# Routed experts: rows loaded in 32-channel pieces and turned in 32x32 blocks on VectorE

## The chip, the cores and the metric

The kernel runs on one NeuronCore of one Trainium2 chip. The metric is the device time of one execution in microseconds, as the median of several runs. A profiled execution has a span (first to last instruction) and a time of its own, which is a little longer than the span.

## What is computed

One layer on 32 sequences of 256 tokens with 128 channels, all in fp32: an RWKV-like attention, a layer norm, then a mixture of experts with a second layer norm. Only the routed experts matter here. Of 16 experts each of the 8,192 tokens goes to the two with the highest logits:

```
logits = x_flat @ router_w + expert_bias
top_vals, top_idx = top_k(logits, 2);  weights = softmax(top_vals)
for e in range(16):
    y_e = relu(x_flat @ w1[e] + b1[e]) @ w2[e] + b2[e]      # 128 -> 512 -> 128
    routed_out += comb[:, e:e+1] * y_e                      # comb: the weights, 0 where not chosen
```

## The kernel before

The attention and the router run first, in a pipeline over 16 units of 512 tokens. While that goes on, POOL scatters each token's row, once per chosen expert, into a DRAM tensor `dispatched_rows`, sorted by expert. A row is 132 floats (`ROW`): 128 channels, the weight (`AT_W`), the row's destination (`AT_DEST`) and two unused.

The routed stage then runs over 80 tiles (`ETILES`) of 256 rows (`ST`), each of one expert; `tile_ri` holds the first row of each tile and `tile_ei` its expert. The engines run loops of their own and meet at semaphores:

- **SP** (`load_rows`, line 288): one DMA per tile puts 256 rows into one of eight buffers (`RING`), as `row_in[i]` of 128 partitions x 2 x 132. Tiles go in pairs: SP waits until the scatters of the pair that used the two buffers before have landed (`e_back`), then for each tile reads its first row into a register (line 287) and issues the DMA. Both DMAs of a pair raise one semaphore `e_rows_in`, and whoever waits, waits for both. The first eight loads are written out ahead of the loop and need no `e_back`.
- **PE**: `e_turn` (line 595) transposes the two 128x128 halves of a tile into PSUM by a matmul with the identity, two tiles ahead; `e_up` (line 604) multiplies by w1 into four blocks of 128x256; `e_down` (line 615) multiplies by w2. In the loop PE does turn(j+2), up(j+1), down(j).
- **DVE**: `e_xT` (line 1274) copies the turned tile from PSUM to `xTe`, one of two buffers; `e_w1` (line 1281) copies the expert's w1 into a ring of four; `e_y` (line 1287) adds the bias to the down product. After up(j) it does xT(j+2), w1(j+3), y(j).
- **ACT**: `e_hid` (line 846) applies bias and relu; `e_weigh` (line 854) multiplies each row by its weight, which it reads from `row_in`.
- **POOL** (line 981): two indirect DMAs per tile scatter the 256 weighted rows into `expert_results`, by the destinations in `row_in`; their landing raises `e_back`.

After the stage the results are read back, summed with the shared expert's output, normed and stored.

Of the kernel before, what the change touches and what calls it, by code (L numbers as in the profile page):

```python
# [6 lines left out]
SEQS, T, C = 32, 256, 128  # L7
# [18 lines left out]
ST = 256  # L26
SUB = ST // 128
RING = 8
W_RING = 4
# [29 lines left out]
def build(nc, hidden, hidden_t, mats_dram, cols_dram, masks_dram, w1_dram, w2_dram, b2_dram, out):  # L59
# [8 lines left out]
    with ctx:  # L68
# [114 lines left out]
        row_in = [r[:, i * SUB:(i + 1) * SUB, :] for r in (rows[0][0], rows[1][0], rows[1][1], rows[0][1]) for i in range(2)]  # L183
# [46 lines left out]
        def _(sp):  # L230
# [51 lines left out]
            def load_rows(j, i):  # L282
                if not (isinstance(j, int) and j < RING):
                    sp.wait_ge(sem(f"e_back{i // 2}"), (j - i) * (2 * SUB * 16 // RING))
                for t in range(2):
                    sp.nop(nofuse=True)
                    r = sp.value_load(tile_ri[0:1, bass.ds(j + t, 1)], min_val=0, max_val=EXPERTS * CAP)
                    sp.dma_start(row_in[i + t], rows_dram[bass.ds(r, ST), :].rearrange("(s p) c -> p s c", p=128)).then_inc(sem(f"e_rows_in{i // 2}"), 16)
# [26 lines left out]
        def _(pe):  # L315
# [276 lines left out]
            def e_turn(j, i):  # L592
                pe.wait_ge(sem(f"e_rows_in{i // 2}"), (j - i) * (32 // RING) + 32)
                for s in range(SUB):
                    last = nc.tensor.transpose(psP[i % 2][:, s * 128:(s + 1) * 128], row_in[i][:, s, 0:C], mat("ident"))  # L595
                last.then_inc(sem("e_turn_ps"))

# [21 lines left out]
            e_turn(0, 0)  # L619
            e_turn(1, 1)  # L620
            e_up(0, 0)
            with pe.Fori(0, ETILES // RING - 1) as ring:
                for i in range(RING):
                    e_turn(pe.snap(ring * RING + (i + 2)), (i + 2) % RING)
                    e_up(pe.snap(ring * RING + (i + 1)), (i + 1) % RING)
                    e_down(pe.snap(ring * RING + i), i)
            for j in range(ETILES - RING, ETILES):
                if j + 2 < ETILES:
                    e_turn(j + 2, (j + 2) % RING)
                if j + 1 < ETILES:  # L630
                    e_up(j + 1, (j + 1) % RING)
                e_down(j, j % RING)
# [16 lines left out]
        def _(act):  # L649
# [200 lines left out]
            def e_weigh(j, i):  # L850
                p = i % 2
                act.wait_ge(sem("e_y"), j + 1)
                for s in range(SUB):
                    last = A(yw[i][:, s, :], ye[p][:, s, :], ACT.Copy, scale=row_in[i][:, s, AT_W:AT_W + 1])  # L854
                last.then_inc(sem("e_yw"))
# [28 lines left out]
        def _(pool):  # L884
# [91 lines left out]
            with pool.Fori(0, ETILES // RING) as ring:  # L976
                for i in range(RING):
                    pool.wait_ge(sem("e_yw"), ring * RING + (i + 1))
                    pool.nop(nofuse=True)
                    for s in range(SUB):  # L980
                        G.indirect_dma_start(back_dram[:, :], bass.IndirectOffsetOnAxis(row_in[i][:, s, AT_DEST:AT_DEST + 1].bitcast(u32), 0),  # L981
# [16 lines left out]
        def _(dve):  # L998
# [273 lines left out]
            def e_xT(j, p):  # L1272
                dve.wait_ge(sem("e_turn_ps"), j + 1)
                V.tensor_copy(xTe[p], psP[p][:, 0:ST]).then_inc(sem("e_xT"))  # L1274
# [20 lines left out]
            with dve.Fori(0, ETILES // W_RING - 1) as quad:  # L1295
                for i in range(W_RING):
                    dve.wait_ge(sem("e_up_ps"), quad * W_RING + (i + 1))
                    e_xT(dve.snap(quad * W_RING + (i + 2)), i % 2)
                    e_w1(dve.snap(quad * W_RING + (i + 3)), (i + 3) % W_RING)
                    e_y(dve.snap(quad * W_RING + i), i % 2)  # L1300
            for j in range(ETILES - W_RING, ETILES):
                if j + 2 < ETILES:
                    dve.wait_ge(sem("e_up_ps"), j + 1)
                    e_xT(j + 2, j % 2)
# [110 lines left out]
```

## Time and profile before

| | us |
|---|---|
| median of 3 runs (range) | 920.1 (919.25 to 928.51) |
| profiled execution, its own time | 918.65 |
| its span | 916.8 |
| PE busy in the span | 806.0 |
| POOL, ACT, DVE busy | 554.7, 488.2, 484.5 |

Instructions that only issue DMAs, compute registers or wait are not counted as busy, so SP has no row in the table. PE is TensorE's matmuls, PEld its weight loads, which overlap with them. DMA shares are means over 16 DMA engines. A group of matmuls in fp32 shows two records for each matmul of the code in some lines. "q1" is the DMA queue of SP, "q0" that of POOL.

### The profile page before, as it was taken

Reading aid. Unit: us, or ns where it says so; the run is one execution under the profiler, and the core shown is the slowest. Engines: PE = TensorE matmul, PEld = TensorE weight load, DVE = VectorE, ACT = ScalarE, POOL = GpSimd, SP = SyncE. Lnnn points to the kernel's source line nnn. Section 1 sums busy time; section 2 is a strip of 40 time slices with the busy share of each in tenths; the row PEclk is TensorE's granted clock in tenths of the full one; section 3 lists DMA queues with packets and bytes.
Section 4 is the critical chain, followed back from the end, with each engine's and each line's share of the span. In section 5 each row is a group of like instructions: output and inputs, shape, how many; then the busy total and the mean of one; then the engine's idle time right before and its main releaser. Section 6 shows DMA issues by size and latency. Waiting matters only on the chain.

```text
span 916.8 us, 24239 instructions
## 1 busy us (share of the span) xinstructions
PE 806.0 (88%) x8068; PEld 585.4 (64%) x8069; DVE 484.5 (53%) x1464; ACT 488.2 (53%) x1153; POOL 554.7 (61%) x695
## 2 busy tenths in 40 slices
PE   4778989899998999999987768999999999999492
PEld 1345556555564565555645537999999999999441
DVE  2446877667767776677675532333333333233166
ACT  2245656555645565556553323565666556555337
POOL 5345577777867777778677561555555554555444
PEclk9888999989989989899899858999999999999886
DMA  4001101211121012111110712222222222222294
GB/s 160 13 25 42 35 28 57 63 41 39 57 63 54 26 54 66 33 47 55 51 40 24 256 47 56 71 71 66 70 67 67 63 69 67 55 65 59 68 345 138
DMA packets 70388, 63.44 MB, mean 69 GB/s; under 512 B 8066, under 2 KB 61704, under 8 KB 70176
## 3 DMA queue, kind: packets, MB, share of 16 engines
q1 hardware_dynamic: 60816, 44.99, 17.1%
q0 software_dynamic: 9216, 17.07, 5.8%
q8 instruction: 52, 0.85, 0.4%
q14 instruction: 32, 0.26, 0.1%
q10 hardware_dynamic: 272, 0.26, 0.1%
HBM read 38.75 MB, written 25.63 MB: 70 GB/s over the span
## 4 chain that ended last, share of the span: by engine, by line
PE 46%; POOL 13%; issue 8%; another core or an unknown queue 8%; DVE 4%; ACT 3%; DMA 3%; DVEq 2%; POOLq 0%; SPq 0%; ACTq 0%
PE psB L604 12%; PE psO L615 12%; POOL w_ring L937 6%; PE psO L540 5%; POOL dispatched_rows L957 3%; PE psP L331 2%; PE psB L442 2%; PE psB L484 2%; POOL K L926 2%; PE psP L595 2%; PE psB L474 1%; PE psP L412 1%; PE psO L496 1%; ACT w_sb L875 1%
## 5 line engine op out<-in xcount | busy, mean ns | idle before, releaser
L981 POOL DMA_INDIRECT expert_results<-yw_all,rows x160 | 157.9, 987 | 155.5 <-ACT yw_all L854 126.9
L615 PEld LDWEIGHTS psO<-w_sb,hide 128*128 128x128 f32 x1280 | 155.2, 192 | 5.6 <-issue 1.7
L615 PE MATMUL psO<-w_sb,hide 128*128 x1280 | 156.2, 275 | 0.7 <-ACT hide L846 0.7
L846 ACT ACTIVATE hide<-psB,w_ring 128x256 f32<-128x256 f32 x320 | 125.0, 473 | 56.9 <-PE psB L604 54.2
L604 PE MATMUL psB<-x1T,w_ring 128*128 128x256 f32 x640 | 153.3, 383 | 0.2 <-DVE x1T L1274 0.2
L957 POOL DMA_INDIRECT dispatched_rows<-rows,slot x128 | 126.8, 991 | 41.0 <-issue 32.2
L604 PEld LDWEIGHTS psB<-x1T,w_ring 128*128 128x128 f32 x640 | 116.6, 192 | 13.3 <-issue 0.6
L1287 DVE TENSOR_TENSOR K<-psO,b_sb 128x256 f32<-128x256 f32 x80 | 34.0, 425 | 169.0 <-PE psO L615 133.3
L937 POOL TENSOR_TENSOR w_ring<-w_ring,tot 128x128 f32<-128x128 f32 (+2 forms) x160 | 122.3, 785 | 0.0
L854 ACT ACTIVATE yw_all<-K,rows 128x128 f32<-128x128 f32 x160 | 55.5, 394 | 79.4 <-issue 48.4
L924 POOL TENSOR_TENSOR tot<-tot 128x128 f32<-128x128 f32 (+4 forms) x80 | 22.1, 276 | 119.3 <-ACT tot L708 57.4
L1025 DVE SCALAR_TENSOR_TENSOR psP<-psP,cols,delta 128x512 f32<-128x512 f32 x80 | 57.2, 752 | 56.5 <-PE psP L331 56.2
L540 PE MATMUL psO<-x1T,mats 128*128 128x512 f32 x128 | 75.5, 674 | 3.9 <-issue 2.0
L547 PE MATMUL psO<-mats,hide 128*128 128x128 f32 x512 | 69.9, 295 | 2.6 <-issue 1.7
L547 PEld LDWEIGHTS psO<-mats,hide 128*128 128x128 f32 x512 | 64.3, 205 | 8.7 <-issue 4.1
L809 ACT ACTIVATE hide<-psO,cols 128x512 f32<-128x512 f32 x64 | 43.7, 683 | 30.9 <-PE psO L540 28.1
L1036 DVE TENSOR_TENSOR mixed<-psP,hT 128x512 f32<-128x512 f32 x80 | 52.0, 683 | 0.4
L1281 DVE COPY w_ring<-w_sb 128x516 f32 x80 | 34.4, 429 | 32.5 <-issue 32.5
L442 PEld LDWEIGHTS psB<-w_ring,K 64*32 64x32 f32 x2048 | 21.0, 114 | 44.5 <-issue 43.6
L944 POOL TENSOR_TENSOR o_rstd<-o_var,minus_half 128x16 f32<-128x16 f32 x16 | 46.9, 2930 | 0.4 <-issue 0.4
L331 PE MATMUL psP<-adapt1a,mats 32*128 32x512 f32 x128 | 39.3, 690 | 5.8 <-ACT adapt1a L665 4.7
L442 PE MATMUL psB<-w_ring,K 64*32 64x64 f32 x2048 | 31.7, 237 | 13.4 <-POOL w_ring L937 13.3
(175 smaller groups left out, 1328.8 us busy)
## 6 DMA issues: line engine op xcount, KB each, us to landing
rows<-dispatched_rows SPq DMA_DIRECT2D x80, 132.0 KB
w_sb<-expert_results SPq DMA_DIRECT2D x8, 1024.0 KB, 11.0
h_res<-in_hidden SPq DMA_DIRECT2D x16, 256.0 KB
out<-w_sb SPq DMA_DIRECT2D x16, 256.0 KB, 2.3
hT<-in_hidden_t SPq DMA_DIRECT2D x15, 256.0 KB, 4.4
w_sb<-in_w SPq DMA_DIRECT2D x14, 256.0 KB
expert_results<-yw_all,rows POOLq DMA_INDIRECT x160
dispatched_rows<-pad_rows SPq DMA_DIRECT2D x17, 132.0 KB
```

Of the source, the lines that this page charges most:

```text
L331: mm(ps, w, a, start=True, stop=True, **kw).then_inc(sem(f"mix_ps{n}"))
L442: last = mm(to, k, r, start=True, stop=True, tile_position=(64 * b, 32 * c4))
L540: mm(O1, mat("shared_w1")[:, c * 128:(c + 1) * 128], x1T[u % 2][:, :], start=True, stop=True).then_inc(sem(f"hid_ps{c}"))
L547: last = mm(O1[:, j * 128:(j + 1) * 128], hid[:, c, j * 128:(j + 1) * 128], mat("shared_w2")[:, c * 128:(c + 1) * 128], start=(c == 0), st ...
L604: last = mm(up_ps(p)[:, c // 2, (c % 2) * ST:(c % 2 + 1) * ST], w1b[i % W_RING][:, c * 128:(c + 1) * 128], xTe[p], start=True, stop=True)
L615: last = mm(psO[:, p, s * 128:(s + 1) * 128], hide[p][:, c, s * 128:(s + 1) * 128], w2_sb[:, bass.ds(e, 1), c, :].rearrange("p e c -> p (e ...
L846: last = A(hide[p][:, c, :], psB[:, 2 * p + c // 2, (c % 2) * ST:(c % 2 + 1) * ST], ACT.Relu, bias=w1b[i % W_RING][:, HIDDEN + c:HIDDEN + ...
L854: last = A(yw[i][:, s, :], ye[p][:, s, :], ACT.Copy, scale=row_in[i][:, s, AT_W:AT_W + 1])
L937: last = G.tensor_tensor(r, r, l, ALU.mult)
L957: G.indirect_dma_start(rows_dram[:, :], bass.IndirectOffsetOnAxis(slot[u % 2][:, j, k:k + 1], 0), rows[k][u % 2][:, j, :], None).then_inc( ...
L981: G.indirect_dma_start(back_dram[:, :], bass.IndirectOffsetOnAxis(row_in[i][:, s, AT_DEST:AT_DEST + 1].bitcast(u32), 0), yw[i][:, s, :], N ...
L1025: V.scalar_tensor_tensor(ps, ps, col(f"x_bias{n}"), delta[:, :, :], ALU.add, ALU.mult).then_inc(sem(f"mul{n}"))
```

## The change

Each tile's load becomes five DMAs: four for 32 channels each, which land on 32 partitions as `row_block` (partition 32q+p, block b, channel c holds row 32b+p's channel 32q+c), and one for the last four columns of each row, which lands as `row_ends` in the old arrangement. DVE transposes `row_block` in 32x32 blocks, which leaves the channel on the partition and the row along the free axis: `xTe` as before. PE's `e_turn` and its semaphore go. `e_xT` waits for the rows itself, and picks one of the eight buffers, so that DVE's loop is written out eight tiles deep instead of four. ACT and POOL read weight and destination from `row_ends`.

```diff
--- before.py
+++ after.py
@@ -180,7 +180,10 @@
         yw_all = sb("yw_all", [128, RING, SUB, C])
         tile_ei = sb("tile_ei", [1, ETILES], i32)
         tile_ri = sb("tile_ri", [1, ETILES], i32)
-        row_in = [r[:, i * SUB:(i + 1) * SUB, :] for r in (rows[0][0], rows[1][0], rows[1][1], rows[0][1]) for i in range(2)]
+        row_in = [r[:, i * SUB:(i + 1) * SUB, :].rearrange("p s c -> p (s c)") for r in (rows[0][0], rows[1][0], rows[1][1], rows[0][1]) for i in range(2)]
+        LOADS = C // 32 + 1
+        row_block = [r[:, 0:ST] for r in row_in]
+        row_ends = [r[:, ST:SUB * ROW].rearrange("p (s c) -> p s c", c=ROW - C) for r in row_in]
         xTe = [x1T[0][:, i * ST:(i + 1) * ST] for i in range(2)]
         ye = [K[i].rearrange("p (s c) -> p s c", c=C) for i in range(2)]
         yw = [yw_all[:, i, :, :] for i in range(RING)]
@@ -285,7 +288,10 @@
                 for t in range(2):
                     sp.nop(nofuse=True)
                     r = sp.value_load(tile_ri[0:1, bass.ds(j + t, 1)], min_val=0, max_val=EXPERTS * CAP)
-                    sp.dma_start(row_in[i + t], rows_dram[bass.ds(r, ST), :].rearrange("(s p) c -> p s c", p=128)).then_inc(sem(f"e_rows_in{i // 2}"), 16)
+                    for q in range(C // 32):
+                        sp.dma_start(row_block[i + t][q * 32:(q + 1) * 32, :].rearrange("p (b c) -> p b c", c=32),
+                                     rows_dram[bass.ds(r, ST), q * 32:(q + 1) * 32].rearrange("(b p) c -> p b c", p=32)).then_inc(sem(f"e_rows_in{i // 2}"), 16)
+                    sp.dma_start(row_ends[i + t], rows_dram[bass.ds(r, ST), C:ROW].rearrange("(s p) c -> p s c", p=128)).then_inc(sem(f"e_rows_in{i // 2}"), 16)
             done(sp, "base_out", UNITS - 2)
             for j in range(0, RING, 2):
                 if j == RING - 2:
@@ -589,12 +595,6 @@
             pe.wait_ge(sem("tile_table"), 1)
             up_ps = lambda p: psB[:, 2 * p:2 * p + 2, :]
 
-            def e_turn(j, i):
-                pe.wait_ge(sem(f"e_rows_in{i // 2}"), (j - i) * (32 // RING) + 32)
-                for s in range(SUB):
-                    last = nc.tensor.transpose(psP[i % 2][:, s * 128:(s + 1) * 128], row_in[i][:, s, 0:C], mat("ident"))
-                last.then_inc(sem("e_turn_ps"))
-
             def e_up(j, i):
                 p = i % 2
                 pe.wait_ge(sem("e_xT"), j + 1)
@@ -616,17 +616,12 @@
                                   w2_sb[:, bass.ds(e, 1), c, :].rearrange("p e c -> p (e c)"), start=(c == 0), stop=(c == HC - 1))
                 last.then_inc(sem("e_down_ps"))
 
-            e_turn(0, 0)
-            e_turn(1, 1)
             e_up(0, 0)
             with pe.Fori(0, ETILES // RING - 1) as ring:
                 for i in range(RING):
-                    e_turn(pe.snap(ring * RING + (i + 2)), (i + 2) % RING)
                     e_up(pe.snap(ring * RING + (i + 1)), (i + 1) % RING)
                     e_down(pe.snap(ring * RING + i), i)
             for j in range(ETILES - RING, ETILES):
-                if j + 2 < ETILES:
-                    e_turn(j + 2, (j + 2) % RING)
                 if j + 1 < ETILES:
                     e_up(j + 1, (j + 1) % RING)
                 e_down(j, j % RING)
@@ -851,7 +846,7 @@
                 p = i % 2
                 act.wait_ge(sem("e_y"), j + 1)
                 for s in range(SUB):
-                    last = A(yw[i][:, s, :], ye[p][:, s, :], ACT.Copy, scale=row_in[i][:, s, AT_W:AT_W + 1])
+                    last = A(yw[i][:, s, :], ye[p][:, s, :], ACT.Copy, scale=row_ends[i][:, s, AT_W - C:AT_W - C + 1])
                 last.then_inc(sem("e_yw"))
 
             e_hid(0, 0)
@@ -978,7 +973,7 @@
                     pool.wait_ge(sem("e_yw"), ring * RING + (i + 1))
                     pool.nop(nofuse=True)
                     for s in range(SUB):
-                        G.indirect_dma_start(back_dram[:, :], bass.IndirectOffsetOnAxis(row_in[i][:, s, AT_DEST:AT_DEST + 1].bitcast(u32), 0),
+                        G.indirect_dma_start(back_dram[:, :], bass.IndirectOffsetOnAxis(row_ends[i][:, s, AT_DEST - C:AT_DEST - C + 1].bitcast(u32), 0),
                                              yw[i][:, s, :], None, bounds_check=TRASH - 1, oob_is_err=False).then_inc(sem(f"e_back{i // 2}"), 16)
 
 
@@ -1269,9 +1264,10 @@
             dve.wait_ge(sem("b2_ready"), 1)
 
 
-            def e_xT(j, p):
-                dve.wait_ge(sem("e_turn_ps"), j + 1)
-                V.tensor_copy(xTe[p], psP[p][:, 0:ST]).then_inc(sem("e_xT"))
+            def e_xT(j, i):
+                dve.wait_ge(sem(f"e_rows_in{i // 2}"), (j - i) * (LOADS * 32 // RING) + LOADS * 32)
+                dve.nop(nofuse=True)
+                V.transpose(xTe[i % 2], row_block[i]).then_inc(sem("e_xT"))
 
             def e_w1(j, i):
                 e = dve.value_load(tile_ei[0:1, bass.ds(j, 1)], min_val=0, max_val=EXPERTS - 1)
@@ -1292,16 +1288,16 @@
                 e_w1(j, j)
                 if j < 2:
                     e_xT(j, j)
-            with dve.Fori(0, ETILES // W_RING - 1) as quad:
-                for i in range(W_RING):
-                    dve.wait_ge(sem("e_up_ps"), quad * W_RING + (i + 1))
-                    e_xT(dve.snap(quad * W_RING + (i + 2)), i % 2)
-                    e_w1(dve.snap(quad * W_RING + (i + 3)), (i + 3) % W_RING)
-                    e_y(dve.snap(quad * W_RING + i), i % 2)
-            for j in range(ETILES - W_RING, ETILES):
+            with dve.Fori(0, (ETILES - 1) // RING) as ring:
+                for i in range(RING):
+                    dve.wait_ge(sem("e_up_ps"), ring * RING + (i + 1))
+                    e_xT(dve.snap(ring * RING + (i + 2)), (i + 2) % RING)
+                    e_w1(dve.snap(ring * RING + (i + 3)), (i + 3) % W_RING)
+                    e_y(dve.snap(ring * RING + i), i % 2)
+            for j in range((ETILES - 1) // RING * RING, ETILES):
                 if j + 2 < ETILES:
                     dve.wait_ge(sem("e_up_ps"), j + 1)
-                    e_xT(j + 2, j % 2)
+                    e_xT(j + 2, (j + 2) % RING)
                 if j + 3 < ETILES:
                     e_w1(j + 3, (j + 3) % W_RING)
                 e_y(j, j % 2)
```

## Rows read from the trace of the kernel before

**Rows 1.** Windows view: length; PE, PEld, DVE, ACT, POOL busy us; clock, DMA share.

```profile
600.00:840.00 240.00, 240.00 (x1671) 226.23 (x1670) 76.65 (x190) 142.60 (x383) 126.29 (x128) 1.00 0.25 66
```

**Rows 2.** Timeline, one tile: start us, us, engine, line, operation, count, idle before.

```profile
689.94 1.97 PEld L615 LDWEIGHTS psO<-w_sb,hide 128*128 128x128 f32 x16
...
691.83 0.98 POOL L981 DMA_INDIRECT expert_results<-yw_all,rows  x1 [0.30 <-issue]
691.83 0.26 PEld L595 LDWEIGHTS psP<-mats,rows 128*128 128x128 f32 x2
...
692.05 1.60 PEld L604 LDWEIGHTS psB<-x1T,w_ring 128*128 128x128 f32 x8
...
693.67 1.97 PEld L615 LDWEIGHTS psO<-w_sb,hide 128*128 128x128 f32 x16
...
694.95 1.59 SPq L288 DMA_DIRECT2D rows<-dispatched_rows  x2
```

**Rows 3.** Groups by shape, DVE: line, operation, tiles, shapes, count, busy us, mean ns.

```profile
L1274 DVE COPY x1T<-psP 128x256 f32<-128x256 f32 x80 | 33.4, 418 | 8.6 <-PE psP L595 5.9 <-issue 0.2
...
L1092 DVE STREAM_TRANSPOSE w_sb<-w_sb 128x512 f32<-128x512 f32 x16 | 11.4, 712 | 2.1
L1141 DVE STREAM_TRANSPOSE logits<-logits_T 128x128 f32<-128x128 f32 x16 | 5.0, 312 | 8.9 <-issue 4.8 <-ACT logits_T L799 3.3
```

**Rows 4.** Timeline of SP: first and eighth load, and a pair in the loop.

```profile
552.77 0.39 SPq L288 DMA_DIRECT2D rows<-dispatched_rows  x1
...
560.83 0.38 SPq L288 DMA_DIRECT2D rows<-dispatched_rows  x1
...
605.40 2.02 SPq L288 DMA_DIRECT2D rows<-dispatched_rows  x2
```

**Rows 5.** Source view of lines 287 and 288: ns min/median/max, first and last start.

```profile
L287 SPq FUSED_REGOPS  x152: 2/135/411, 552.3 to 840.7; - x152
L287 SPq TENSOR_LOAD <-tile_ri x80: 3/267/472, 551.8 to 840.4; - x80
L287 SPq SEQ_ASSERT  x80: 3/18/261, 552.5 to 840.9; - x80
...
L288 SPq FUSED_REGOPS  x80: 3/42/529, 552.6 to 840.9; - x80
L288 SPq MOVE rows<-dispatched_rows x80: 3/29/703, 552.7 to 841.0; - x80
L288 SPq DMA_DIRECT2D rows<-dispatched_rows x80: 3/377/705, 552.8 to 841.1; - x80
```

**Rows 6.** Source view of line 615: PE's register work for the down product.

```profile
L615 PEldq FUSED_REGOPS  x320: 46/46/51, 563.0 to 857.5; - x160
```

**Rows 7.** Timeline of SP: loads with fixed addresses; h_res has 512 pieces, cols 128.

```profile
1.16 0.42 SPq L232 DMA_DIRECT2D cols<-in_cols  x1
...
3.05 0.44 SPq L242 DMA_DIRECT2D h_res<-in_hidden  x1
3.53 0.51 SPq L238 DMA_DIRECT2D hT<-in_hidden_t  x1
```

**Rows 8.** DMA view, 600 to 700 us: packets, MB, share of 16 engines.

```profile
q1 hardware_dynamic: 7381, 3.67, 15.2%
q0 software_dynamic: 1728, 3.28, 10.5%
```

**Rows 9.** DMA view, 3.09 to 3.16 us: queue of the 92-byte rows of `cols`.

```profile
q1 hardware_dynamic: 21, 0.00, 22.5%
```

**Rows 10.** Chain that ended last, around the stage's start: start us, us, what.

```profile
553.93 2.16 DMA rows<-dispatched_rows
556.09 0.14 issue
...
557.50 3.75 PE psB L604 x8
```

**Rows 11.** Timeline of PEld: the up product of tile 78, the last but one.

```profile
849.20 1.60 PEld L604 LDWEIGHTS psB<-x1T,w_ring 128*128 128x128 f32 x8
```

## Prediction

> **What bounds the kernel now.** The windows view comes first. From 600 to 840 us, inside the routed stage, PE is busy for 240.00 of 240 us at a granted clock of 1.00, the 2.4 GHz level, and ACT, the next engine, for 142.60 [rows 1]. So in this stage only what leaves PE, or takes PE's place as the bound, changes the end. The timeline of one tile splits PE's work: weight loads for a down product start at 689.94, for the turn at 691.83, for the up product at 692.05, for the next down product at 693.67 [rows 2]. That is 1.89 + 0.22 + 1.62 = 3.73 us a tile, and 80 tiles of it are 298 of the 916.8 us. The other engines have room: DVE is busy for 76.65 of the 240 us [rows 1]. SP, which issues the row loads, is the engine to watch, since busy times leave it out; its own timeline is the third view [rows 4], the source view of its lines the fourth [rows 5], the DMA table the fifth [rows 8].
>
> **What leaves PE and DVE.** The two transposes of a tile go: 80 x 0.22 = 17.6 us, if nothing else binds. On DVE a copy from PSUM of 0.418 us becomes a transpose of 128x256. The trace has such transposes at 128x128, 0.312 us, and at 128x512, 0.712 us; on the line between them 128x256 costs 0.445 us [rows 3]. DVE pays 0.03 us more per tile, inside the two thirds of the stage in which it idles [rows 1]; without that cover it would be 80 x 0.03 = 2 us.
>
> The wait for the rows moves from PE's queue to DVE's. Behind it on DVE stand the copy of the expert's weights for tile j+3 and the addition for tile j; ACT's weighing and POOL's scatter of tile j wait for the latter. PE used to turn tile j+2 before the up product of j+1; now DVE turns it about there, after its addition for j-1, and PE needs it 1.62 + 1.89 = 3.5 us later. I cost the move at nothing while rows arrive as early as they do today. The new slices that ACT and POOL read are still one column by 128 partitions, and DVE's loop only unrolls eight tiles instead of four: nothing.
>
> **What is added on SP.** One load per tile becomes five, each with its own address. Before the loop, SP issues eight loads, the first at 552.77 and the last at 560.83: 8.06 / 7 = 1.15 us a tile, with an issue of 0.38 to 0.39 us in it [rows 4]. The rest is register work: reading the tile's start row (0.267), an integer step (0.135 to 0.15) and an assertion (0.018), once per tile; then an address computation (0.042) and a move (0.029) per DMA [rows 5]. These six sum to 0.88 us, so the gaps between them take 0.27 / 6 = 0.045 us each. A further DMA on the same row costs 0.377 + 0.042 + 0.029 + 3 x 0.045 = 0.58 us if its address is computed anew. That it is, is read from PE: the down product takes eight matmuls at four different offsets from one expert number, and 320 address steps for 80 tiles are four a tile, one per offset [rows 6]. If address and move were shared it would be 0.377 + 0.045 = 0.42. Loads with fixed addresses start 0.48 us apart, at 3.05 and 3.53 [rows 7], between the two. I take 0.58, since five offsets differ.
>
> Does the number of pieces lengthen an issue? The load of 512 pieces at 3.05 us issues in 0.44 us, that of 128 at 1.16 in 0.42 [rows 7]: no. A dearer one, of 0.51 us in the crowded first microseconds [rows 7], is the upper bound of an issue.
>
> In the loop two loads of a pair span 1.59 us [rows 2] or 2.02 us [rows 4] from the first start to the second's end, so 1.2 to 1.6 us between starts; counting the branch I take 1.28 us a tile for one DMA. Five cost 1.28 + 4 x 0.58 = 3.60 us; before the loop 1.15 + 2.32 = 3.47. PE without the turn needs 3.73 - 0.22 = 3.51. **SP becomes the bound, by 0.09 us a tile.**
>
> **What is added on the DMA engines.** A tile's load goes from 256 packets of 528 B (and 16 that signal) to 1,024 of 128 B, 256 of 16 B and 80 that signal: 85 per engine instead of 17. From 600 to 700 us the queue's 7,381 packets took 15.2% of 16 x 100 us, 33 ns each; the scatters' 1,728 packets took 10.5%, 168 us for 27 tiles, 0.39 us per tile and engine [rows 8]. At 33 ns the loads take 85 x 0.033 = 2.8 us, with the scatters 3.2 us of 3.60. From below: 21 packets of the load of 92-byte rows took 22.5% of 16 x 0.07 us, 12 ns each [rows 9], which gives 1.0 + 0.39 = 1.4 us. A 128 B piece is nearer to 92 B than to 528 B, so I take 1.4 us, hidden behind SP; 3.2 us would be hidden too. The Trainium skill says (DMA: Bandwidth & Descriptors, Specifications) that a transfer below 512 B is a read-modify-write and no longer runs at line rate. By it the sum would be that of the third rival below. The 12 ns packets do not show it, but they are few and early, so it keeps a chance.
>
> **Start and end.** The wait covers a pair of tiles, ten DMAs now. Today the pair's second issue at 553.93 lands 2.16 us later, and the first up product starts at 557.50 [rows 10]. Then: last issue at 552.77 + 3.47 + 2.32 = 558.56, landing 560.7, transpose 0.445 with 0.14 us of issue before it [rows 10] and as much taken after it, up product at 561.4: 3.9 us late. At the end SP, reading its first row at 551.8 [rows 5], has done eight tiles at 551.8 + 27.8 = 579.6 and 72 more at 838.8. The last landing is 2.16 - 0.38 us after that, the turn 0.73 us: the up product of tile 78 starts at 841.3. It now starts at 849.20 [rows 11]; what follows it does not change. **Sum: 849.2 - 841.3 = 7.9 us saved.** The profiled execution took 918.65 us, with 1.85 us around its span of 916.8, so it would take 910.8. The median of the runs, 920.1, lies 1.4 us higher; on that footing I say 912. Every 0.1 us of SP time per tile moves the end by 8 us.
>
> **Rivals.** *PE stays the bound*, if SP needs no more than 3.52 us: a load's address or move is shared, or the loop is as quick as the code before it (3.47). Then tile 78's up product starts at 561.4 + (849.2 - 557.5) - 78 x 0.22 = 835.9: 13.3 us saved, 907 on the medians. For it: fixed-address issues 0.48 us apart [rows 7]; against: four address steps for four offsets [rows 6].
>
> *The issue is dearer, and the kernel slower.* The place is SP's issue of each piece. Break-even is where the sum above gives 849.2: 3.60 + 7.9 / 80 = 3.70 us a tile, only 0.02 us more per piece. At 0.51 us an issue (the hT load), five pieces add 5 x 0.13 to 3.60, a tile takes 4.25 us, and the end moves by 80 x 0.65 - 7.9 = 44 us: 964. For it: SP's loop pairs vary by 0.4 us [rows 2, 4]; against: the median issue of these loads is 0.377 [rows 5].
>
> *The packets bind.* With 0.39 us for the scatters, a tile exceeds 3.70 us from (3.70 - 0.39) / 85 = 39 ns a packet. If each short piece were a read and a write, at twice 33 ns, a tile would take 85 x 0.066 + 0.39 = 6.0 us, and 80 x (6.0 - 3.73) + 4 = 186 us come on top: 1,106. Against it stand the 12 ns; for it, that no load of this size and shape is in the trace. The Trainium skill's rule on short transfers (DMA: Bandwidth & Descriptors, Specifications) is one that would bring this.
>
> *The ring of eight buffers.* The loads at 694.95 follow the scatter at 691.83 [rows 2], the second of a tile whose down product began a period before 689.94, at 686.21; an up product starts 1.62 us before the down product behind it. So from the up product of a pair's first tile to the first issue into the buffers of the pair before it pass 1.62 + 694.95 - 686.21 = 10.4 us. Ten issues 2.32 + 1.3 + 2.32 = 5.9, landing 2.16, turn 0.73: 19.2 us, for which three pairs at 3.60 give 21.6. It binds only if landing takes 2.4 us longer, as in the rival before, with which it is counted.
>
> **How the numbers follow.** SP bound at 3.56 to 3.69 us: 0.45, own range 908 to 919. PE bound: 0.20, 905 to 908. Dearer issues: 0.25, 920 to 965. Packets: 0.10, 960 and beyond. A change of 1%, 9.2 us, is about what a measurement here can tell from none. Faster by more: PE's case and the part of SP's below 3.585 us a tile, 0.20 + 0.20 = 0.40. Slower by more: dearer issues beyond 3.81 us and the packets, 0.15 + 0.10 = 0.25. Between: 0.35. The range 904 to 940 leaves out the dearer issues beyond 3.95 us (0.10) and the packets (0.10).
>
> **What the profile would show.** PE's rows of the turn and its weight loads gone, a tile's up and down products 3.51 us if never starved; if SP binds, PE idles before the up product with the rows' DMA or the new transpose as releaser, near 0.1 us a tile, mostly before a pair's first tile, and SP's five issues stand about 0.58 us apart with no wait for the scatters left. The transpose takes 0.445 us. q1 has 1,360 packets a tile; a mean well under 33 ns refutes the packets, over 39 ns proves them. Issues above 0.40 us would prove me wrong upward; only one address step for five loads, downward.

## The result, and the profile after

The changed kernel takes 953.4 us (median; 946.8 to 959.9) where the kernel before, run beside it, takes 922.3 (918.1 to 928.5). The ratio is 1.033, 95% interval 1.029 to 1.037: slower by 31 us, where 912 was forecast and 940 was the upper end.

The profiled execution took 956.68 us, with a span of 954.9. First the page of the kernel after: two rows of the chain that ended last (shares by engine, then by line), and two groups of instructions.

```profile
SPq 22%; issue 17%; PE 10%; POOL 5%; DVE 4%; DMA 2%; ACT 2%; another core or an unknown queue 1%; POOLq 0%; DVEq 0%; ACTq 0%
...
L604 PE MATMUL psB<-x1T,w_ring 128*128 128x256 f32 x640 | 156.2, 388 | 47.8 <-DVE x1T L1270 37.6
...
L1270 DVE STREAM_TRANSPOSE x1T<-rows 128x256 f32<-128x256 f32 x80 | 35.2, 440 | 124.9 <-DMA rows<-dispatched_rows 108.0
```

PE now idles 47.8 us ahead of the up products, mostly for DVE's transpose, which itself waits 108.0 us for the rows. SP's sequencer is the largest part of the chain. The windows view answers to [rows 1]:

```profile
600.00:840.00 240.00, 210.25 (x1393) 193.72 (x1392) 73.15 (x174) 127.59 (x350) 114.49 (x116) 1.00 0.35 61
```

PE is busy for 210.25 of 240 us; it was 240.00. Inside the stage the chain of the kernel after, by line, from 640 to 700 us, names what took its place:

```profile
by line: SPq L292 41.1%; issue 36.6%; SPq L290 11.4%; SPq L294 10.8%; SPq L300 0.9%; SPq L289 0.1%
```

Lines 290, 292 and 294 are SP's reading of a tile's first row, the four piece loads, and the load of the last columns. So SP is the bound, as forecast. What was not forecast is how long it takes. SP's instructions in the source view of lines 292 and 294 (ns: min/median/max):

```profile
L292 SPq FUSED_REGOPS  x320: 2/37/719, 559.4 to 883.2; - x160
L292 SPq MOVE rows<-dispatched_rows x320: 3/29/720, 559.4 to 883.9; - x160
L292 SPq DMA_DIRECT2D rows<-dispatched_rows x320: 2/316/996, 559.5 to 883.9; - x160
...
L294 SPq DMA_DIRECT2D rows<-dispatched_rows x80: 3/389/690, 561.5 to 884.7; - x80
```

(`FUSED_REGOPS` is an address step, `MOVE` a register move, `DMA_DIRECT2D` an issue.) The medians are those that the forecast used or better. But a register move, with a median of 29 ns, sometimes takes 720. SP's timeline shows where; first two tiles ahead of the loop, then two inside it:

```profile
562.71 1.81 SPq L292 DMA_DIRECT2D rows<-dispatched_rows  x4
564.71 0.39 SPq L294 DMA_DIRECT2D rows<-dispatched_rows  x1
565.86 1.82 SPq L292 DMA_DIRECT2D rows<-dispatched_rows  x4
...
642.87 2.71 SPq L292 DMA_DIRECT2D rows<-dispatched_rows  x4
645.63 0.66 SPq L294 DMA_DIRECT2D rows<-dispatched_rows  x1
647.78 2.06 SPq L292 DMA_DIRECT2D rows<-dispatched_rows  x4
```

Ahead of the loop a tile's first piece follows that of the tile before by 565.86 - 562.71 = 3.15 us. In the loop the five issues alone spread over 3.42 us (642.87 to 646.29) instead of 2.39, and the next tile starts 4.91 us after this one. POOL's timeline of the same microseconds:

```profile
642.84 0.98 POOL L976 DMA_INDIRECT expert_results<-yw_all,rows  x1 [2.93 <-ACT yw_all L849]
644.12 0.98 POOL L976 DMA_INDIRECT expert_results<-yw_all,rows  x1 [0.30 <-issue]
645.43 0.98 POOL L976 DMA_INDIRECT expert_results<-yw_all,rows  x1 [0.32 <-issue]
646.72 0.98 POOL L976 DMA_INDIRECT expert_results<-yw_all,rows  x1 [0.30 <-issue]
651.22 0.98 POOL L976 DMA_INDIRECT expert_results<-yw_all,rows  x1 [3.52 <-ACT yw_all L849]
```

POOL scatters two tiles in one go, four indirect DMAs 1.29 us apart, and then nothing for 3.52 us. From the start of the second of a row to about 0.9 us past the end of the last, SP advances in steps of 0.70 us, whatever its instruction is. Counted over SP's loop in this trace, waits left out: 176 steps of more than 0.56 us from the start of one instruction to the next. All 176 lie in or reach into such a stretch (a row being scatters whose starts lie less than 1.6 us apart), and the stretches cover 55% of the loop's time. That coincidence is what the experiments below test. The steps can be seen only in a profiled execution, but the executions without the profiler are as long (median 953.4 us beside 956.7), so they are not put down to the profiler.

### The profile page after: what moved, and what is told of

Same layout as the page of the kernel before. It is cut to its first block, busy times and chain, and to the rows that moved or that the text cites. A ratio compares the mean times of both kernels' runs of the same rounds, so it can differ in the third digit from the quotient of the medians.

```text
span 954.9 us, 24816 instructions
## 1 busy us (share of the span) xinstructions
PE 802.0 (84%) x7908; PEld 578.1 (61%) x7909; DVE 490.1 (51%) x1464; ACT 486.2 (51%) x1153; POOL 554.9 (58%) x695
## 4 chain that ended last, share of the span: by engine, by line
SPq 22%; issue 17%; PE 10%; POOL 5%; DVE 4%; DMA 2%; ACT 2%; another core or an unknown queue 1%; POOLq 0%; DVEq 0%; ACTq 0%
SPq L292 14%; SPq L290 4%; SPq L294 3%; POOL dispatched_rows L952 2%; PE psO L546 2%; POOL w_ring L932 2%; PE psB L490 1%; ACT w_sb L870 1%; DVE f_stats L1318 1%; PE psP L337 1%; DMA out<-w_sb 1%; PE psB L448 1%; PE psO L502 1%; PE psP L418 1%
## 5 line engine op out<-in xcount | busy, mean ns | idle before, releaser
L604 PE MATMUL psB<-x1T,w_ring 128*128 128x256 f32 x640 | 156.2, 388 | 47.8 <-DVE x1T L1270 37.6
L1270 DVE STREAM_TRANSPOSE x1T<-rows 128x256 f32<-128x256 f32 x80 | 35.2, 440 | 124.9 <-DMA rows<-dispatched_rows 108.0
L546 PE MATMUL psO<-x1T,mats 128*128 128x512 f32 x128 | 73.5, 657 | 4.0 <-ACT hide L804 2.6
```

What stands on the lines that cost most here:

```text
L546: mm(O1, mat("shared_w1")[:, c * 128:(c + 1) * 128], x1T[u % 2][:, :], start=True, stop=True).then_inc(sem(f"hid_ps{c}"))
L604: last = mm(up_ps(p)[:, c // 2, (c % 2) * ST:(c % 2 + 1) * ST], w1b[i % W_RING][:, c * 128:(c + 1) * 128], xTe[p], start=True, stop=True)
```

## The experiments

The table gives the routed stage's length in each profiled execution: from the first to the last weight load of the up products (its source view), and per tile, as that length less the 1.5 us of the last tile's own loads, over 79. The stage begins up to 17 us later in some executions than in that of before; kernels whose part ahead of the stage is untouched (e5, e11) begin it 5 and 9 us later too, so the start says little of the change (3.3 us of it are the changed kernel's own, reckoned below). The ratio compares kernels run side by side; the only trace of before is of the session of the prediction. Beside the changed kernel before took 922.3 us, beside e1 to e12 930.9 to 932.5, so the microseconds of an expectation are to be read as ratios, and the lengths of two stages compare two sessions.

| | what is changed | up products, us | a tile | ratio to before (95%) |
|---|---|---|---|---|
| before | | 557.5 to 854.1 | 3.74 | 1 |
| after | | 567.5 to 892.4 | 4.09 | 1.033 (1.029 to 1.037) |
| e1 | after, pieces from fixed addresses | 568.6 to 880.7 | 3.93 | 1.015 (1.010 to 1.020) |
| e2 | after, 1,024-byte pieces | 570.5 to 901.0 | 4.17 | 1.044 (1.040 to 1.048) |
| e4 | after, SP's loop written out | 569.8 to 893.4 | 4.08 | 1.032 (1.027 to 1.037) |
| e12 | before, with the five loads | 566.8 to 895.0 | 4.14 | 1.042 (1.035 to 1.049) |
| e3 | before, without PE's turn | 565.4 to 862.9 | 3.75 | 0.991 (0.987 to 0.995) |
| e5 | before, scatters in fours | 562.7 to 872.8 | 3.91 | 1.016 (1.009 to 1.023) |
| e6 | after, plain writes by ACT | 573.7 to 853.7 | 3.53 | 0.986 (0.979 to 0.992) |
| e7 | e3, a tile's scatters kept apart from the next's | 570.9 to 854.4 | 3.57 | 0.982 (0.975 to 0.990) |
| e8 | after, the same | 567.7 to 888.4 | 4.04 | 1.025 (1.017 to 1.032) |
| e9 | after, each scatter kept apart | 571.3 to 857.7 | 3.61 | 0.993 (0.989 to 0.997) |
| e10 | e9, one load moved to ACT | 574.4 to 858.9 | 3.58 | 0.989 (0.985 to 0.993) |
| e11 | before, each scatter kept apart | 566.6 to 863.3 | 3.74 | 0.999 (0.995 to 1.002) |

**First round: which half, and which part of SP's work?** Four runs, before the scatters were suspected. e1 takes the piece loads' addresses from constants (so other rows are loaded than the tile's).

```diff
-    rows_dram[bass.ds(r, ST), q * 32:(q + 1) * 32].rearrange("(b p) c -> p b c", p=32))...
+    rows_dram[(i + t) * ST:(i + t + 1) * ST, q * 32:(q + 1) * 32].rearrange("(b p) c -> p b c", p=32))...
```

> The changed kernel, but the four piece loads of a tile read at fixed addresses (rows 256 i to 256 i + 255 for buffer i), so their rows are not those of the tile; the fifth load, of the row ends, stays at the tile's address, and SP still reads that from the table. Same five DMAs with the same pieces; eight register instructions fewer per tile on SP. The changed kernel took 953.4 us. Theory 1, SP's instruction stream is the bound (each instruction, wherever it stands, shares in the stalls seen in its trace): SP's tile falls from 4.1 us to about 4.1 x 11/19 to 3.3 us, so that PE's 3.51 us binds: 904 to 925 us. Theory 2, the many short pieces hold SP up (1,280 per tile): the same pieces, so 945 to 957 us.

It saves 0.16 us a tile, and SP is no longer the bound: SP itself now waits for buffers. Waits of SP in e1, 580 to 880 us, then the line of DVE's addition among those of all engines, 600 to 840:

```profile
SPq L289 <- DMA expert_results<-yw_all,rows: 30.7, 24, 3.5
```

```profile
DVE K L1283 <- remote: 119.4, 28, 4.6
```

Yet a tile does not fall to PE's 3.51 us: DVE's addition (line 1283) waits 28 times, up to 4.6 us, for something that the trace does not name. A second cost besides SP's. The ratio, 1.015, lies between the two ranges expected.

e2 loads 32 pieces of 1,024 bytes per DMA where there were 256 of 128 (so rows and channels land in other places).

```diff
-    sp.dma_start(row_block[i + t][q * 32:(q + 1) * 32, :].rearrange("p (b c) -> p b c", c=32),
-                 rows_dram[bass.ds(r, ST), q * 32:(q + 1) * 32].rearrange("(b p) c -> p b c", p=32))
+    sp.dma_start(row_block[i + t][q * 32:(q + 1) * 32, :],
+                 rows_dram[bass.ds(r + q * 64, 64), :].rearrange("(p s) c -> p (s c)", s=2)[:, 0:ST])
```

> The changed kernel, but each of the four piece loads brings 32 pieces of 1,024 B (two whole rows, cut) in place of 256 pieces of 128 B: same bytes, same five DMAs, same addresses to compute, 384 pieces per tile instead of 1,280. The rows that DVE turns are then not arranged as the reference needs. Theory 1 (SP's instruction stream): unchanged, 945 to 957 us. Theory 2 (short pieces hold SP up): SP runs at the 3.15 us a tile that its first tiles take in the changed kernel, PE binds at 3.51 us, 904 to 915 us.

No gain: short pieces are not the cause. That it is 1% slower than the changed kernel is not explained by any run.

e4 writes SP's loop out.

```diff
-            with sp.Fori(0, ETILES // RING - 1) as ring:
-                for i in range(0, RING, 2):
-                    load_rows(sp.snap(ring * RING + (i + RING)), i)
+            for j in range(RING, ETILES, 2):
+                load_rows(j, j % RING)
```

> The changed kernel with SP's loop of nine rounds written out as straight code, everything else the same. Theory 3, the loop is what slows SP (the first tiles, in straight code, take 3.15 us each, the loop's 4.14): SP runs at 3.15 us, PE binds, 904 to 912 us. Theories 1 and 2: the stalls stay, 940 to 957 us.

4.08 us a tile against 4.09: the loop is not the cause.

e3 is the other half alone: one load per tile as before, PE's turn gone, DVE transposing the loaded rows in 32x32 blocks (so the rows reach PE in a wrong order).

```diff
-                    for q in range(C // 32):
-                        sp.dma_start(row_block[i + t][q * 32:(q + 1) * 32, :]...
-                    sp.dma_start(row_ends[i + t], ...
+                    sp.dma_start(row_in[i + t].rearrange("p (s c) -> p s c", c=ROW), rows_dram[bass.ds(r, ST), :].rearrange("(s p) c -> p s c", p=128))...
```

> Only the half of the change on PE and DVE: no turn on PE, DVE transposes in 32x32 blocks, but one load of 256 rows x 528 B per tile as in the kernel before, so that what DVE turns is not arranged as the reference needs. All theories: PE binds at 3.51 us a tile, 80 x 0.22 = 17.6 us less than the kernel before (922.3 us), and the start is no later: 903 to 908 us. If it is not faster, the bound lies elsewhere than on SP: DVE's new wait or its transpose.

By the medians (923.7 beside 932.5 us) half of the 17 us that PE gives up arrive; the stage of the traced execution is no shorter than before's. Less than expected. Windows of e3, then its timeline (DVE and PE), with POOL's beside it:

```profile
600.00:640.00 40.00, 40.00 (x277) 37.70 (x277) 13.43 (x33) 24.75 (x67) 21.46 (x22) 1.00 0.26 70
640.00:800.00 160.00, 152.84 (x992) 136.03 (x990) 49.89 (x123) 85.39 (x245) 83.86 (x84) 1.00 0.24 64
```

```profile
680.05 2.05 PE L612 MATMUL psO<-w_sb,hide 128*128 x16
681.94 1.89 PE L601 MATMUL psB<-x1T,w_ring 128*128 128x256 f32 x8
683.66 1.95 PE L612 MATMUL psO<-w_sb,hide 128*128 x16
685.11 0.42 DVE L1280 TENSOR_TENSOR K<-psO,b_sb 128x256 f32<-128x256 f32 x1 [4.49 <-remote]
...
686.03 1.96 PE L601 MATMUL psB<-x1T,w_ring 128*128 128x256 f32 x8 [0.42 <-DVE x1T L1267]
```

```profile
679.17 0.98 POOL L973 DMA_INDIRECT expert_results<-yw_all,rows  x1 [3.04 <-ACT yw_all L846]
680.46 1.01 POOL L973 DMA_INDIRECT expert_results<-yw_all,rows  x1 [0.30 <-issue]
681.77 0.98 POOL L973 DMA_INDIRECT expert_results<-yw_all,rows  x1 [0.30 <-issue]
683.06 0.98 POOL L973 DMA_INDIRECT expert_results<-yw_all,rows  x1 [0.30 <-issue]
```

Until 640 us PE is never idle; then it loses 7.16 of 160 us. The addition at 685.11 needs the down product that starts at 680.05 and ends at 682.10, and should follow it by 0.2 us, as it does in the first tiles; it comes 2.8 us later than that, and so does the record of its semaphore. While additions are on time, up to the 22nd tile, the up products are 3.51 us apart, as expected; from there to tile 61 it is 3.84 on average. The delay ends about 1 us after the last of four scatters in a row. And it feeds itself: the late addition of one tile comes just ahead of the next tile's, so ACT hands POOL two tiles at once, and POOL again has four scatters in a row.

**Second round: is it the scatters?** Two theories now: A, a scatter that follows another without a gap slows SP to steps of 0.70 us and makes PE's completion signals late; B, the stalls belong to the new code or to PE's faster pace. e5 puts the kernel before to the test: POOL waits for both tiles of a pair.

```diff
-                for i in range(RING):
-                    pool.wait_ge(sem("e_yw"), ring * RING + (i + 1))
+                for i in range(0, RING, 2):
+                    pool.wait_ge(sem("e_yw"), ring * RING + (i + 2))
                     ...
+                    for t in range(2):
                         for s in range(SUB):
```

> Kernel before, but POOL waits for the second tile of a pair and then scatters both, so that four indirect DMAs stand in a row instead of two. Theory A (a scatter that follows another without a gap slows SP's instructions to 0.70 us each and makes PE's completion signals late, up to 3 us): VectorE's addition comes 2 to 3 us after the down product from the first tiles on instead of 0.2 us, and the up products' spacing goes from 3.736 to between 3.75 and 3.98 us; ratio to before 1.00 to 1.02. Theory B (the stalls belong to the new code or to PE's faster pace, the scatters have nothing to do with them): POOL is not on the path, additions stay 0.2 us behind, spacing 3.736, ratio 1.000 within 0.003.

POOL's work is unchanged in amount, and the kernel loses 1.6%. Not all of that need be the scatters' rows: buffers come free later too, and PE waits 4.9 us for rows between 600 and 840 us. The test of A is the additions, which are now late from tile 5 on. Waits of DVE and of PE, 600 to 840 us, in e5:

```profile
DVE K L1288 <- remote: 96.7, 23, 7.5
...
PE psP L595 <- DMA rows<-dispatched_rows: 4.9, 4, 3.4
```

and in the kernel before, where those of DVE lie in its last twenty tiles:

```profile
DVE K L1287 <- remote: 23.5, 6, 4.4
```

B falls here: no line of the change is in e5. e6 goes the other way, the changed kernel with no indirect DMA in the stage.

```diff
+                act.wait_ge(sem("e_yw"), j + 1)
+                ...
+                for s in range(SUB):
+                    act.dma_start(back_dram[bass.ds(to + s * 128, 128), :], yw[i][:, s, :]).then_inc(sem(f"e_back{i // 2}"), 16)
...
-            with pool.Fori(0, ETILES // RING) as ring:
-                ... G.indirect_dma_start(back_dram ...
```

> The changed kernel, but the two scatters of a tile are replaced by two plain writes of the same 2 x 128 rows to rows in order, issued by ACT (so the output is not permuted back: the scatter is left out). Theory A: no slow stretches are left on SP, its loop takes what the code ahead of the loop took, 3.15 to 3.25 us a tile, PE is the bound at 3.51 to 3.55 us, some 48 us less than the changed kernel: ratio to before 0.98 to 0.99. Theory B (SP's own instructions, the five loads, or the ring): SP stays at 4.1 us a tile, ratio 1.03.

Both costs are gone at once. e6, windows, then the source view of SP's line 292:

```profile
600.00:840.00 240.00, 240.00 (x1639) 225.84 (x1638) 83.31 (x206) 153.57 (x411) 0.00 (x0) 1.00 0.46 76
```

```profile
L292 SPq FUSED_REGOPS  x320: 37/37/48, 565.5 to 840.7; - x160
L292 SPq MOVE rows<-dispatched_rows x320: 29/29/38, 565.6 to 840.8; - x160
L292 SPq DMA_DIRECT2D rows<-dispatched_rows x320: 316/318/680, 565.6 to 840.8; - x160
```

The move that took up to 720 ns takes at most 38. PE is busy for 240.00 of 240 us. As many bytes are written, so their amount is not the cause. But they go by another engine's queue and to rows in order, where POOL's go to scattered rows: whether it is POOL's making of indirect DMAs or the scattered writes, e6 leaves open. That their timing matters at the same addresses, e9 shows below.

e7 and e8 keep one tile's two scatters apart from the next tile's: POOL also waits for the up product of j+2.

```diff
+                if not isinstance(j, int) or j + 3 <= ETILES:
+                    pool.wait_ge(sem("e_up_ps"), j + 3)
```

> As the run with one load per tile and the 32x32 transposes (PE's turn is left out, so the rows reach PE in a wrong order), but POOL scatters tile j only once the up product of tile j+2 is done, so that two tiles' scatters never stand in a row. Theory A: additions stay 0.2 us behind the down product through the whole stage, spacing of the up products 3.51 instead of 3.815 us, some 24 us less than that run: ratio to before 0.965 to 0.975. Theory B: spacing 3.8, ratio 0.99.

> The changed kernel with the same wait on POOL (tile j is scattered once the up product of j+2 is done). Theory A: additions no longer come late; SP still meets one slow stretch per tile, from the second scatter's start to about 0.6 us past its end, 1.6 us of which each instruction takes 0.7 us: two or three stalls a tile, 3.15 plus 0.6 to 1.2, so 3.75 to 4.15 us a tile; ratio 1.00 to 1.03. Theory B: 4.14, ratio 1.03.

In e7 additions follow the down product by 0.2 us up to tile 59, with scatters in twos, 1.29 us apart and then 2.0 to 2.5, and the up products are 3.51 us apart, as theory A wants. That does not show two in a row to be harmless: here each product ends 0.3 to 0.6 us before the second scatter starts (e12 below has the other case). From tile 60 on rows of three and four come back, and with them the late additions: 3.57 us a tile and 0.982, where A's range ended at 0.975.

The rows come back after a scatter that is late in every run with indirect DMAs. The second of tile 56, otherwise 1.29 us behind the first, starts 3.05 us behind it in before, after, e1 to e5, e7, e8 and e12, and 3.8 to 4.8 us in e9 to e11; what holds POOL there is open. In the kernel before the late additions begin at tile 59. POOL's timeline there:

```profile
776.37 0.98 POOL L981 DMA_INDIRECT expert_results<-yw_all,rows  x1 [1.46 <-ACT yw_all L854]
779.42 1.15 POOL L981 DMA_INDIRECT expert_results<-yw_all,rows  x1 [2.07 <-ACT yw_all L854]
```

e8 decides little. Its wait did not keep the tiles apart: rows of four are still there, and 32 of 80 additions are late by more than 1 us. SP, the bound, still meets scatters in a row: 4.04 us a tile, inside the range of theory A but close to B's 4.14.

**Third round: a gap before every scatter.** e9 makes the second scatter of a tile wait as well, for the down product of j+1.

```diff
                 for s in range(SUB):
+                    if s and (not isinstance(j, int) or j + 2 <= ETILES):
+                        pool.wait_ge(sem("e_down_ps"), j + 2)
```

> The changed kernel, with POOL's two scatters of a tile set apart: the first goes once the up product of j+2 is done, the second once the down product of j+1 is done, so that starts are about 1.95 and 1.56 us apart instead of 1.29 us. Theory A1 (the slow stretch on SP and the late signals of PE begin only where a scatter follows another without a gap): no slow stretch is left, SP takes 3.15 to 3.3 us a tile, PE is the bound at 3.51 to 3.55; 45 us less than the changed kernel, ratio to before 0.975 to 0.99. Theory A2 (any scatter slows SP, with a gap or without): SP meets two slow stretches a tile, 4.0 to 4.2 us, ratio 1.02 to 1.035.

A wait added to POOL, and the changed kernel gets 4% shorter: from 1.033 to 0.993. Timelines of SP and of POOL in e9:

```profile
642.80 2.00 SPq L292 DMA_DIRECT2D rows<-dispatched_rows  x4
644.98 0.39 SPq L294 DMA_DIRECT2D rows<-dispatched_rows  x1
```

```profile
641.37 0.98 POOL L979 DMA_INDIRECT expert_results<-yw_all,rows  x1 [0.75 <-issue]
643.16 0.98 POOL L979 DMA_INDIRECT expert_results<-yw_all,rows  x1 [0.80 <-issue]
644.89 0.98 POOL L979 DMA_INDIRECT expert_results<-yw_all,rows  x1 [0.75 <-issue]
```

Scatters 1.73 to 1.79 us apart, and SP's five issues take 2.57 us instead of 3.42. The up products are 3.51 us apart for the first 54 tiles; the stage as a whole, 3.61, is a little above the range expected. In SP's loop 54 slow steps are left of 176, 24 of them outside any row of scatters. Up to the scatters of tile 48, where the gaps hold, there are 18, against 115 in the changed kernel; the others come later, when scatters draw as close as 1.29 us again. So the gap takes most of the effect away, not all. e10 also moves the load of the last columns to ACT, four tiles ahead.

```diff
-                    sp.dma_start(row_ends[i + t], ...
+            def e_ends(j, i):
+                ...
+                r = act.value_load(tile_ri[0:1, bass.ds(j, 1)], min_val=0, max_val=EXPERTS * CAP)
+                act.dma_start(row_ends[i], rows_dram[bass.ds(r, ST), C:ROW].rearrange("(s p) c -> p s c", p=128)).then_inc(sem(f"e_rows_in{i // 2}"), 16)
```

> As the run with the scatters set apart, and the load of the last four columns of a row is issued by ACT instead of SP, four tiles ahead. By theory A1 it changes nothing, PE is the bound already (ratio 0.975 to 0.99); by A2 SP has four loads instead of five and needs 0.5 us less undisturbed, 0.65 with its share of the stalls: 3.4 to 3.55 us a tile, PE and SP about level, ratio 0.98 to 1.00. ACT has 2.2 us of work a tile and gets about 1.1 more.

Of the versions that compute the whole layer this has the shortest median, 920.5 us beside 931.7 of the kernel before, though not clearly below e9's 922.6. Its ratio lies in the ranges of both forms of the theory, so it does not decide between them. Its windows:

```profile
600.00:770.00 170.00, 170.00 (x1161) 159.94 (x1160) 61.18 (x145) 108.27 (x288) 95.47 (x96) 1.00 0.42 72
770.00:860.00 90.00, 86.63 (x584) 80.36 (x583) 30.65 (x72) 53.18 (x148) 48.23 (x49) 1.00 0.35 58
```

PE is never idle until 770 us; then some scatters come closer together again and PE loses 3.37 us. What brings the rows back there is open; the second scatter of tile 56 starts 4.80 us behind the first here.

> The kernel before, with the two scatters of a tile set apart in the same way. Theory A1: the late additions of its last twenty tiles (up to 2.8 us) go; spacing of the up products 3.732 to the end of the stage: 1 to 3 us less, ratio 0.997 to 1.000. If the wait itself hurts (a scatter later by up to 2 us, and so the buffers), ratio over 1.003.

e11 is the kernel before with e9's gaps: 0.999, within its interval of no change. Its late additions shrink to a few, but PE had hidden most of them.

e12 changes the loads alone: five DMAs a tile, while PE still turns (the pieces as they lie) and DVE still copies.

```diff
-                    last = nc.tensor.transpose(psP[i % 2][:, s * 128:(s + 1) * 128], row_in[i][:, s, 0:C], mat("ident"))
+                    last = nc.tensor.transpose(psP[i % 2][:, s * 128:(s + 1) * 128], row_block[i][:, s * 128:(s + 1) * 128], mat("ident"))
```

> Only the loads are changed: five DMAs a tile into the new arrangement, while PE's transposes and VectorE's copy from PSUM stay as in the kernel before (PE turns the pieces as they lie, so the turn of the rows is left out). Theory A (SP's loop, slowed by POOL's scatters in a row, is what costs the time, whatever PE does): 4.05 to 4.15 us a tile as in the changed kernel, ratio to before 1.025 to 1.035. Rival (the loads alone hide behind PE's 3.73 us, and only with the new wait on VectorE do they cost): up products 3.73 to 3.85 us apart, ratio 1.00 to 1.01.

4.14 us a tile with PE's turn in place: SP's loop sets the time, and what PE is spared does not show. The ratio, 1.042, is above the range expected. By the medians the change splits into loads that cost 36 us (966.7 beside 930.9, e12) and a turn that saves 8 to 9 (e3).

e12 also shows a late addition behind two scatters alone. The down product starts at 704.64 and ends at 706.59, after the second scatter has started; the addition, due 0.2 us later, comes at 708.05. Eight products of e12 that end 0.28 to 0.70 us after the second scatter's start are late by 0.8 to 1.3 us.

```profile
704.64 1.95 PE L621 MATMUL psO<-w_sb,hide 128*128 x16
705.02 0.98 POOL L987 DMA_INDIRECT expert_results<-yw_all,rows  x1 [1.42 <-ACT yw_all L860]
706.31 0.98 POOL L987 DMA_INDIRECT expert_results<-yw_all,rows  x1 [0.30 <-issue]
708.05 0.42 DVE L1293 TENSOR_TENSOR K<-psO,b_sb 128x256 f32<-128x256 f32 x1 [2.54 <-PE psO L621]
```

## Why the prediction was wrong, point by point

**PE's share: right.** The turn was put at 0.22 us a tile, the rest at 3.51. e6, where nothing else binds, shows 280.0 us from first to last weight load, 3.53 a tile with the start; between 600 and 840 us PE never idles.

**DVE's transpose: right.** 0.445 us was forecast, 440 ns is the mean in the page.

**SP becomes the bound: right in kind.** An address is computed per DMA, as read from [rows 6]: 320 address steps and 320 moves on line 292. Ahead of the loop a tile takes 3.15 us where 3.47 was forecast; a further DMA there costs (3.15 - 1.15) / 4 = 0.50 us, between the 0.42 and 0.58 of the forecast. Undisturbed, SP would have needed less than PE: in e6, with the same five loads, it waits for buffers.

**SP's loop: the step that failed.** The forecast put the loop 0.13 us above the code ahead of it (3.60 against 3.47). SP's own pace in the loop, from first piece to first piece, is 4.14 us a tile, 0.99 above the 3.15 ahead of it. The term was worked out as "1.28 us a tile for one DMA" plus four times the quiet price, from two loop pairs, 1.59 us [rows 2] and 2.02 us [rows 4]. That difference of 0.4 us was the thing itself: the longer pair holds one gap of 0.69 us between a register move and its DMA. SP's loop in the kernel before has 17 such slow steps, the changed one 176. The two pairs give 1.21 and 1.64 us between starts; the forecast took a value near the shorter as SP's own time, and multiplied only the quiet part by five. Slow steps fall where SP works while scatters stand in a row; that overlap grew from 42 to 148 us, and the steps grew still faster, from 0.4 to 1.2 per microsecond of it, for a reason that is open. The maxima in [rows 5], a move of 29 ns median that once took 703 and a register step that took 411 and 529, said that some instructions of SP are at times ten to twenty times as long, and were not followed up by asking when; an issue of 0.705 us stood there too, above the 0.51 that the forecast called the upper bound.

**At the end of the stage.** A tile of SP's loop takes 4.14 - 3.60 = 0.54 us more than forecast (0.86 of slow steps beyond those forecast, less 0.32 for cheaper quiet code), and 72 tiles x 0.54 = 39 us. The forecast was 7.9 us saved; less 39 that is 31 us lost, the difference of the medians. From first to last weight load the stage grew by 324.9 - 296.6 = 28.3 us. It also starts later after SP's first row: 567.5 - 558.5 = 9.0 us, where 561.4 - 551.8 = 9.6 was forecast and 557.5 - 551.8 = 5.7 stood before. Those 3.3 and the 28.3 make 31.6.

**The rivals.** *Dearer issues* had the sign and the size (from 3.70 us a tile the kernel is slower; at 4.25, 964 us), but not the mechanism: the median issue is 316 to 389 ns, and it is SP's whole instruction stream that halts, register moves included. Its chance, 0.25, was too low, since the two unequal pairs spoke for it. *PE stays the bound* failed only for the slow steps. *The packets* fall:

```profile
q1 hardware_dynamic: 32133, 3.19, 26.3%
q0 software_dynamic: 1536, 2.95, 8.8%
```

This is the DMA view of the kernel after, 600 to 700 us, as [rows 8] of before: 0.263 x 1,600 us over 32,133 packets is 13.1 ns each, near the 12 of [rows 9]. The rule of the Trainium skill on transfers below 512 B (DMA: Bandwidth & Descriptors, Specifications) would have made this rival likely; in this trace no second access shows in the time of a 128-byte packet. *The ring of eight* did not bind: SP is short of time, not of buffers; it waits for them only where it is faster, in e1 (30.7 us), e6 (9.7) and e10 (6.4).

**What no part of the prediction held** is the second cost: with PE faster, additions drift together, scatters come in fours, and PE's signals arrive up to 3 us late. It costs e3 at least half its gain. The kernel before shows it in its last twenty tiles, as waits of DVE with an unnamed releaser; the rows read for the prediction ended at one clean tile [rows 2].

**What stays open:** why SP and PE are held up by POOL's indirect DMAs. The runs show when it happens (in rows; seldom at 1.73 to 1.79 us between starts; in e6, without indirect DMAs in the stage, 2 slow steps of 176 are left, both of them issues), not through what.

## What to carry to other kernels

When a change multiplies the instructions of an engine that issues DMAs, read the maxima of its register instructions as well as the medians, and find out what else runs when they are long: a 29 ns move that took 700 ns was a neighbour's doing here, and was paid many more times once the engine worked longer. Spacing out the indirect DMAs of an engine that has time to spare was worth 37 us in the changed kernel (1.033 against 0.993 of 931 us), more than the change could ever give, and nothing in the kernel before (0.999); look for it where an engine waits although what it waits for has ended. A difference between two samples of the same step is a finding to be explained before either goes into a sum.

## What the runs showed of the hardware

- While POOL runs indirect DMAs 1.29 us apart, from the second on, SP often takes 0.70 us for steps that otherwise take 0.03 to 0.4 us: register moves, address steps and DMA issues alike (720 ns at most for a move in the kernel after, 38 ns in e6).
- Where a product of PE ends while they stand in a row, its signal reaches DVE late: up to 3 us behind four (4.49 us of idle time on DVE at 685.11 in e3), 0.8 to 1.3 us behind two (e12). Those signals of DVE's own that are recorded there come 0.01 us after their instruction; others have no record there.
- At starts 1.73 to 1.79 us apart, the indirect DMAs do this seldom: up to tile 48, 18 slow steps of SP in e9's loop instead of 115 (54 instead of 176 in the whole loop).
- In every trace with indirect DMAs the second scatter of tile 56 starts 3.05 to 4.80 us behind the first instead of 1.29 (1.78 in e9); what holds it is open.
- 128-byte packets take 13.1 ns on average with the 16- and 4-byte ones among them, and five loads with addresses from a register issue 0.50 us apart.
